# Value-output products kept in DRAM, weight chunks spread, and a reordered quantised feed-forward tile in a two-layer gated block

## What was changed

Three parts. The eight products of the first half are stored to a DRAM tensor (`keep`, on SyncE's queue) and loaded again in the second half (`bring`, on GpSimd's queue), so that `wout`, `wout_high` and `wout_low` run in the first half alone; `wout_high` of a run waits until the stores of the run before have landed. The sign chunks go in fives instead of sixes over runs 9 to 15, the first three of a run before its slots and the other two in the slots 16 to 20, and the weights of the next run are now issued ahead of the chunks. In the feed-forward tile the maximum is taken block by block behind each product, the scaling goes from VectorE to ScalarE, and the rounding of the next inputs and the statistics move behind the first and second block.

```diff
@@ -158,6 +158,7 @@
...
     RUNS = 2 * PAIRS
+    kept_m = nc.dram_tensor("wout_parts", (PAIRS, 2, DC, 2 * D), F32).ap()
@@ -195,7 +196,7 @@
...
         signs = sb("ffn_signs", [128, CW], BF16)
-        FIRST_SUM, FIRST_SIGN, EACH = 1, PAIRS + 1, 6
+        FIRST_SUM, EACH_SUM, FIRST_SIGN, EACH_SIGN = 1, 6, PAIRS + 1, 5
...
@@ -224,6 +226,7 @@
...
         ITEMS = 2 * HB
+        SCALE_AT, SIGN_AT = (ITEMS, ITEMS + 2), (ITEMS + 2, ITEMS + 4)
@@ -241,9 +244,10 @@
...
-        def chunks_of(n, first):
-            return range(max(0, (n - first) * EACH), max(0, min(len(chunks), (n - first + 1) * EACH)))
+        def chunks_of(n, again):
+            first, each = (FIRST_SIGN, EACH_SIGN) if again else (FIRST_SUM, EACH_SUM)
+            return range(max(0, (n - first) * each), max(0, min(len(chunks), (n - first + 1) * each)))
@@ -294,32 +298,41 @@
...
                         load_chunk(1)
-                    for c in chunks_of(n, FIRST_SUM):
+                    for c in chunks_of(n, False):
...
                             load_chunk(c + 2)
-                    if n == FIRST_SUM + -(-len(chunks) // EACH) - 1:
+                    if n == FIRST_SUM + -(-len(chunks) // EACH_SUM) - 1:
...
-                def refill_signs(n):
-                    for c in chunks_of(n, FIRST_SIGN):
+                def refill_signs(n, which):
+                    for c in chunks_of(n, True)[which]:
...
+                def keep(n):
+                    sp.wait_ge(m_low, 2 * n + 2)
+                    for i, m in enumerate((mh, ml)):
+                        sp.dma_start(kept_m[n, i], m[:].rearrange("p h d -> p (h d)").bitcast(F32)).then_inc(m_out, 16)
...
                     refill_sums(n - 1)
-                    refill_signs(n - 1)
+                    refill_signs(n - 2, slice(3, None))
                     if n == RUNS:
+                        refill_signs(n - 1, slice(0, None))
...
                         core.load_packed(sp, x_mid, 0)
+                    if n <= PAIRS + 1:
+                        keep(n - 2)
@@ -328,6 +341,7 @@
...
                         load_chunk(1)
+                    refill_signs(n - 1, slice(0, 3))
@@ -396,6 +410,13 @@
...
+                def bring(n):
+                    pool.wait_ge(m_out, 32 * PAIRS)
+                    pool.wait_ge(o_psum, n * HB)
+                    for i, m in enumerate((mh, ml)):
+                        pool.dma_start(m[:].rearrange("p h d -> p (h d)"),
+                                       kept_m[n - PAIRS, i].bitcast(F32R)).then_inc(m_in, 16)
@@ -408,6 +429,8 @@
...
                         rotate(1, range(HB))
+                    if n >= PAIRS:
+                        bring(n)
@@ -528,7 +551,7 @@
...
                         pe.wait_ge(v_low, n * HB + b)
-                    else:
+                    elif n < PAIRS:
@@ -538,8 +561,10 @@
...
                     pe.wait_ge(v_low, n * HB + b + 1)
-                    if b == 0:
+                    if b == 0 and n < PAIRS:
                         pe.wait_ge(m_low, n * 2 + 2)
+                    elif b == 0:
+                        pe.wait_ge(m_in, 32 * (n - PAIRS + 1))
@@ -585,10 +610,12 @@
...
                         pe.wait_ge(kv_low, n // PAIRS * HB + HB)
-                    wout(n, 0)
+                    if n < PAIRS:
+                        wout(n, 0)
...
                     widen(n, 3, 0)
-                    wout(n, 1)
+                    if n < PAIRS:
+                        wout(n, 1)
@@ -657,6 +684,8 @@
...
                     act.wait_ge(m_psum, n * 2 + h + 1)
+                    if n:
+                        act.wait_ge(m_out, 32 * n)
@@ -668,10 +697,10 @@
...
-                    for first, again in ((FIRST_SUM, False), (FIRST_SIGN, True)):
-                        if k >= len(chunks_of(n, first)):
+                    for again in (False, True):
+                        if k >= len(chunks_of(n, again)):
                             continue
-                        c = chunks_of(n, first)[k]
+                        c = chunks_of(n, again)[k]
@@ -683,14 +712,19 @@
...
                 def pair(n):
+                    summing = len(chunks_of(n, False)) > 0
                     chunk(n, 0)
-                    chunk(n, 1)
+                    if summing:
+                        chunk(n, 1)
                     high(n, 2)
-                    chunk(n, 2)
+                    chunk(n, 2 if summing else 1)
                     high(n, 3)
-                    chunk(n, 3)
-                    chunk(n, 4)
-                    chunk(n, 5)
+                    if summing:
+                        chunk(n, 3)
+                        chunk(n, 4)
+                        chunk(n, 5)
+                    else:
+                        chunk(n, 2)
@@ -704,7 +738,8 @@
...
                     qk_high(n, 0)
-                    wout_high(n, 0)
+                    if n < PAIRS:
+                        wout_high(n, 0)
@@ -713,7 +748,7 @@
...
                                            accum_out=sums[:, s % 4:s % 4 + 1]).then_inc(s_exp, 1)
-                        if s == 0:
+                        if s == 0 and n < PAIRS:
@@ -731,6 +766,8 @@
...
                                      ).then_inc(t_out, 1)
+                        if s in SCALE_AT and not summing:
+                            chunk(n, 3 + SCALE_AT.index(s))
@@ -828,9 +865,9 @@
...
                 def chunk(n, k):
-                    if k >= len(chunks_of(n, FIRST_SIGN)):
+                    if k >= len(chunks_of(n, True)):
                         return
-                    c = chunks_of(n, FIRST_SIGN)[k]
+                    c = chunks_of(n, True)[k]
@@ -909,7 +943,7 @@
...
                             rope(n, 3, 1 + WIDEN_LAST.index(s))
-                        if s in (MIX - 2, MIX - 1):
+                        if s in (MIX - 2, MIX - 1) and n < PAIRS:
@@ -929,6 +963,8 @@
...
                             scale()
+                        if s in SIGN_AT:
+                            chunk(n, 3 + SIGN_AT.index(s))
...
@@ -1157,6 +1195,12 @@
...
+                def scaled(t):
+                    n, par = rows_of_tile(t), t % 2
+                    act.wait_ge(h_small, t * 3 + 2)
+                    act.activation(h[0:n, par, :], h[0:n, par, :], ACT.Identity, bias=rnd[0:n, 0:1],
+                                   scale=hinv[0:n, par:par + 1]).then_inc(h_mul, 1)
@@ -1179,6 +1223,7 @@
...
                     widen(t, NC - 1)
+                    scaled(t)
@@ -1207,23 +1252,23 @@
...
-                def widen(t):
-                    n = rows_of_tile(t)
-                    dve.wait_ge(scales, 2 * t + 2)
-                    for c in range(NC):
-                        cs = slice(c * 512, (c + 1) * 512)
-                        dve.wait_ge(u_psum, t * NC + c + 1)
-                        dve.wait_ge(g_out, t * NC + c + 1)
-                        dve.scalar_tensor_tensor(out=h[0:n, t % 2, cs], in0=ps[0:n, 2 + c % 2, :],
-                                                 scalar=uscale[0:n, t:t + 1], in1=h[0:n, t % 2, cs],
-                                                 op0=ALU.mult, op1=ALU.mult).then_inc(u_out, 1)
-                def quantise(t):
+                def widen(t, c):
+                    n, par = rows_of_tile(t), t % 2
+                    cs = slice(c * 512, (c + 1) * 512)
+                    dve.wait_ge(u_psum, t * NC + c + 1)
+                    dve.wait_ge(g_out, t * NC + c + 1)
+                    dve.scalar_tensor_tensor(out=h[0:n, par, cs], in0=ps[0:n, 2 + c % 2, :],
+                                             scalar=uscale[0:n, t:t + 1], in1=h[0:n, par, cs],
+                                             op0=ALU.mult, op1=ALU.mult).then_inc(u_out, 1)
+                    dve.wait_ge(u_out, t * NC + c + 1)
+                    dve.tensor_reduce(hpart[0:n, par, c:c + 1], h[0:n, par, cs], AX.X, ALU.max,
+                                      apply_absolute_value=True).then_inc(h_part, 1)
+                def h_scales(t):
...
                     k = slice(par, par + 1)
-                    dve.wait_ge(u_out, t * NC + NC)
-                    dve.tensor_reduce(hmax[0:n, k], h[0:n, par, :], AX.X, ALU.max,
-                                      apply_absolute_value=True).then_inc(h_max, 1)
+                    dve.wait_ge(h_part, t * NC + NC)
+                    dve.tensor_reduce(hmax[0:n, k], hpart[0:n, par, :], AX.X, ALU.max).then_inc(h_max, 1)
@@ -1231,9 +1276,9 @@
...
                                       ALU.mult).then_inc(h_small, 1)
-                    dve.wait_ge(h_small, t * 3 + 3)
-                    dve.tensor_scalar(h[0:n, par, :], h[0:n, par, :], hinv[0:n, k], ROUND,
-                                      ALU.mult, ALU.add).then_inc(h_mul, 1)
+                def h_quantise(t):
+                    n, par = rows_of_tile(t), t % 2
@@ -1246,6 +1291,12 @@
...
+                def batch_stats(g, half):
+                    dve.wait_ge(core.rows_in[g], 16 * GB)
+                    for b in range(2):
```

(28 more changed lines are left out.)

## What the kernel has to compute

```python
# x: (16, 100, 512), context: (16, 361, 128), 16 heads of 128 (heads are taken in pairs)
q_hk = (hidden_q @ Wq.T).reshape(Bv, Sv, H, K)
q_big = apply_rope(einsum('bshk,hkq->bshq', q_hk, w_kc_q))
q_r = einsum('bshq,hqr->bhsr', q_big, W_qr)
k_r = einsum('bld,hdr->bhlr', kv_r, W_kr)
attn = softmax(einsum('bhsr,bhlr->bhsl', q_r, k_r))
ctx_c = einsum('bhsl,bld->bhsd', attn, kv_r)
ctx_lat = einsum('bhsd,hkd->bhsk', ctx_c, w_kc_kv)      # kernel: w_kc_kv and Wo multiplied first
return ctx @ Wo.T
# ...
# FFN: gate, up and down weights are turned to signs
scale = mean(abs(w)) + EPS; wq = clip(round(w / scale), -1, 1)
s = max(abs(x), axis=-1) / 127 + EPS; xq = clip(round(x / s), -128, 127)
y = einsum('bsi,oi->bso', xq, wq) * xs * ws
return qlinear(silu(qlinear(x, w_gate)) * qlinear(x, w_up), w_down)
# then a causal attention and a mixture of seven experts and a shared one
```

## Where the time went without the edit

| what | value |
|---|---|
| time, median of 3 (lowest to highest) | 2133.57 us (2132.03 to 2138.41) |
| profiled execution, its span | 2135.03 us, 2133.3 us |
| busy share: PE, weight load, DVE, ACT, POOL | 88%, 69%, 66%, 45%, 32% |
| latent attention, first half (68 to 614 us): PE, DVE busy | 520.0, 396.4 of 546.0 us |
| latent attention, second half (614 to 1080 us): PE, DVE busy | 415.9, 347.3 of 466.0 us |
| feed-forward (1080 to 1310 us): PE, DVE, ACT busy | 165.1, 149.7, 69.5 of 230.0 us |
| one run without chunks (split of weights at 441.79, next at 502.58 us) | 60.8 us |
| five runs with sign chunks (splits at 655.86 and 990.65 us) | 334.8 us, 67.0 us each |
| DMA issue to landing: chunk of 384 KB, 1024 KB, weights of 1856 KB | 3.3, 5.1, 7.6 us |
| feed-forward, one usual gap of PE behind DVE (at 1170.5 us), the longest | 2.80 us, 15.1 us |

### One profiled run, no edit

One profiled execution on the slowest core, in us unless ns is written; L12 is line 12 of the kernel. 1 busy time (PEld: TensorE's weight loads), 2 busy tenths in 40 slices (PEclk: granted clock), 3 DMA queues, 4 the chain that ended last, 5 costly groups with the idle time before them and its releaser, 6 DMA issues. The chain is left out here.

```text
span 2133.3 us, 31242 instructions
## 1 busy us (share of the span) xinstructions
PE 1870.0 (88%) x11258; PEld 1465.9 (69%) x11258; DVE 1414.6 (66%) x2782; ACT 950.9 (45%) x2029; POOL 676.3 (32%) x628
## 2 busy tenths in 40 slices
PE   4899999999889888988967857899867889999997
PEld 4677777777677667766744423566545789999996
DVE  5776776777777876778666675477654535666664
ACT  3444444444434433443333322555424236666664
POOL 4323212225412231223110130232221464665653
PEclk9999999999999999999989988799978999999999
DMA  4022221120112332121060000000013247777774
GB/s 193 16 81 79 80 78 38 49 79 31 51 57 81 125 103 76 40 87 51 1 250 24 30 24 31 18 2 1 1 56 119 84 100 204 236 237 235 234 235 91
DMA packets 52397, 192.38 MB, mean 90 GB/s; under 512 B 7678, under 2 KB 11902, under 8 KB 41494
## 3 DMA queue, kind: packets, MB, share of 16 engines
q1 hardware_dynamic: 40550, 167.01, 22.1%
q0 software_dynamic: 11408, 23.37, 5.8%
q10 hardware_dynamic: 288, 0.00, 0.0%
HBM read 156.99 MB, written 33.36 MB: 89 GB/s over the span
## 5 line engine op out<-in xcount | busy, mean ns | idle before, releaser
L359 POOL TENSOR_TENSOR la_q_roped<-la_q_roped 128x400 f32<-128x400 f32 x128 | 136.2, 1085 | 698.4 <-DVE la_q_roped L808 698.3
L713 ACT ACTIVATE la_probs<-banks,la_minus_max 100x361 f32<-100x361 f32 x256 | 144.4, 564 | 195.6 <-DVE la_minus_max L901 195.6
L808 DVE TENSOR_TENSOR la_q_roped<-banks,la_rope_q 128x400 f32<-128x400 f32 x384 | 197.4, 566 | 19.6 <-PE banks L469 9.8
L2041 DVE TENSOR_TENSOR ex_weights_low<-ex_raw_weights,ex_weights_high 128x2048 fp32r<-128x2048 f32 x60 | 137.6, 2293 | 52.3 <-ACT ex_weights_high L1936 51.9
L523 PEld LDWEIGHTS banks<-identity,la_probs 100*121 100x121 f32 x768 | 113.4, 185 | 71.3 <-DVE la_probs L908 48.9
L908 DVE TENSOR_SCALAR la_probs<-la_probs,la_rsum 100x361 f32<-100x361 f32 x256 | 149.3, 583 | 9.1
L901 DVE TENSOR_REDUCE la_minus_max<-banks 100x1 f32<-100x361 f32 x256 | 135.1, 528 | 25.9 <-PE banks L514 19.3
L534 PE MATMUL banks<-la_probs_t,la_kv_rows 121*128 121x200 f32 x768 | 151.4, 333 | 0.0
L1088 PE MATMUL banks<-qf_sign_weights,qf_x_quant_t 128*128 128x512 bf16 (+1 forms) x416 | 106.1, 408 | 50.5 <-DVE qf_hidden L1217 48.4
L523 PE MATMUL banks<-identity,la_probs 100*121 100x100 f32 x768 | 126.5, 273 | 21.6 <-DVE la_probs L908 18.4
L2308 POOL TENSOR_TENSOR ex_g_low<-ex_g,ex_g_high 128x256 fp32r<-128x256 f32 (+1 forms) x104 | 86.6, 949 | 181.4 <-ACT ex_g_high L1980 181.0
(11 more groups left out here) (334 smaller groups left out, 5308.2 us busy)
## 6 DMA issues: line engine op xcount, KB each, us to landing
ex_raw_weights<-w_exp SPq DMA_DIRECT2D x60, 1024.0 KB, 5.1
la_weights<-w_pack SPq DMA_DIRECT2D x15, 1856.0 KB, 7.6
la_kv_turned<-w_ffn SPq DMA_DIRECT2D x30, 384.0 KB, 3.3
la_rope_k<-w_ffn SPq DMA_DIRECT2D x30, 384.0 KB, 3.4
qf_sign_weights<-ffn_signs SPq DMA_DIRECT2D x3, 2048.0 KB, 13.8
ffn_signs<-la_ffn_signs SPq DMA_DIRECT2D x30, 192.0 KB, 2.1
residual<-x SPq DMA_DIRECT2D x2, 2048.0 KB, 14.7
out<-ex_block_out POOLq DMA_DIRECT2D x13, 256.0 KB, 4.3
```

Source lines behind the costliest of these rows:

```text
L359: pool.tensor_tensor(roped[:, h, 0, c, :], roped[:, h, 0, c, :], roped[:, h, 1, 1 - c, :], ALU.add).then_inc(b_add, 1)
L713: act.activation(prob[:, s % 4, 0:L], ps[0:S, s % 2, 0:L], ACT.Exp, bias=nmax[:, s % 4:s % 4 + 1], accum_out=sums[:, s % 4:s % 4 + 1]).the ...
L808: dve.tensor_tensor(roped[:, h, v, c, :].rearrange("p (b s) -> p b s", b=GB), ps[:, B_BANKS[k % 2], 0:NT].rearrange("p (b s) -> p b s", b=GB),
L2041: dve.tensor_tensor(wl[:, m, :], raw[:, m, :], wh[:, m, :].bitcast(F32), ALU.subtract).then_inc(w_low[m], 1)
```

## Timing with the edit

Run time went down by 2.8%.

| what | before | after |
|---|---|---|
| time, median (lowest to highest) | 2133.83 us (2132.03 to 2138.41) | 2073.76 us (2071.27 to 2075.8) |
| ratio of the times, 95% interval | | 0.9715 [0.9696, 0.9733] |
| span of the profiled execution | 2133.3 us | 2073.8 us |
| latent attention, first half, to the split of weights of run 8 | 576.4 us | 589.7 us: 13.3 longer |
| latent attention, second half, to the first instruction of GpSimd in the feed-forward stage | 515.0 us | 499.3 us: 15.7 shorter |

The stage limits are starts of GpSimd's instructions in the traces: 576.40, 1091.40 and 1333.03 us before, 589.71, 1089.05 and 1274.05 us after. The kernel is 60 us faster, and the feed-forward stage alone accounts for it; the two halves of latent attention cancel.

A forecast was written before the change was run, and what follows sets the result against it. TensorE was taken as the nearly full engine in all stages touched. Terms: 35 + 15 + 18 - 15 = 53 us less, from 2133.6 to about 2081 us, put at 2084 us as gaps seldom close wholly; range 2060 to 2112 us.

The forecast's parts named there:

- The feed-forward stage was to give 35 us: Feed-forward: taking work out of VectorE's chain ahead of its gate-times-up product recovers 35 of TensorE's 48.4 us idle.
- Nearly 4 us were to leave this chain: Feed-forward tile: spreading the maximum and moving the scaling to ScalarE takes nearly 4 us off VectorE's chain; usual gap 2.8 us.
- The one gap of 15.1 us: Feed-forward: the one gap of 15 us, where GpSimd's weight split slows VectorE, stays in part.
- The first half was to lose 15 us: Latent attention, first half: ScalarE waits for late-queued product stores to land, 3 us in each of five pairs, 15 us lost.
- The second half was to give 33 us: Latent attention, second half: 15 us from dropping the value-output products and 18 us from fewer sign chunks ahead of ScalarE.
- 15 from the products: Second half: value-output products go, 21 us of TensorE in eight pairs, partly in a gap they filled; 15 us taken.
- 18 from chunks: Second half: with three sign chunks instead of six ahead, ScalarE copies the rank in time; 18 us from waits and longer pairs.

The follow-up runs named there:

- run 8: Not a follow-up: a numbered run inside the kernel's latent attention; its split of weights marks the first half's end, 576.4 us before, 589.7 us after.
- run 10: Not a follow-up: a numbered run inside latent attention's second half; after the full change, six loads of rows (1.5 MB) stand ahead of its weights.

## Afterwards

### Why the prediction held, and which of its steps missed

The kernel went from 2133.8 to 2073.8 us, 60 us, where 2084 us and a range of 2060 to 2112 us had been forecast. The main cause is the feed-forward part, in which VectorE's maximum, scaling and rounding no longer stand ahead of its next product of gate and up: with it alone, and the latent attention of before, the kernel took 2073.6 us, the same as with everything. The stage fell from 241.6 to 185.0 us.

- **The feed-forward stage was to give 35 us; it gave 57.** The mechanism was right: TensorE waited 48.4 us behind VectorE's product of gate and up, since the maximum, the scaling and the rounding of the tile before stood ahead of it. Nearly 4 us were to leave this chain, and did: from the addition of the tile before to the first product it was 6.3 us and is 2.4 us. But the forecast counted only part of the idle time, and nothing of what idling does to the matmuls that follow. The waits of the gate and up matmuls fell from 50.5 to 9.6 us, and PE busy time in the stage from 171.9 to 157.7 us, with a granted clock of 0.86 before and 0.93 after. Per tile: before, 2.8 us of gap in each, and in every second tile a granted clock of 0.89 and 13.3 us of PE busy instead of 11.6 us; after, 11.5 us per tile, all busy, at 1.00. The Trainium skill says in TensorE: Matmul & The Clock Gate, Part 1, that the slow level is the default and activity releases it. The traces agree as far as the granted clock of 0.89 was found only in tiles with the gap of 2.8 us, though every second tile with this gap showed 1.00 too.
- **The one gap of 15.1 us was to stay in part; about 4 us stayed.** Beside GpSimd's split of weights VectorE's work still takes longer (the rounding of 64x512 inputs took 3.36 us at 1218.6 us, that of 128x512 inputs 0.42 us in a usual tile), but the scaling, 4.84 us in that tile before, is now on ScalarE; in the 11.5 us stretch where the split falls TensorE was busy for 7.2 us. With the scaling put back on VectorE the kernel took 2087.3 us, 13.6 us more; the longest wait of the gate and up matmuls was then 7.9 us.
- **The first half was to lose 15 us to stores queued behind the last chunk; it lost 13 to 15.** TensorE waited for ScalarE's first exponentials for 16.8 us in five runs, before for 0.8 us. With the two stores issued ahead of the chunk loads the kernel took 2058.4 us, 15.4 us less, with the same bytes moved.
- **The second half was to give 33 us, 15 from the products and 18 from chunks; it gave 16.** ScalarE's copy of the queries of rank 64 did come in time, and TensorE's 25.4 us of waits for it went. But the change also put 1.86 MB of weights ahead of the sign chunks in the same queue, and the forecast had no term for it: in each run a chunk's signs then waited for the store of the ones before to land (7.3 us in run 10, where rows for the next stage stood ahead too), VectorE waited 20.3 us in all, and TensorE 21.2 us in the five longest of its waits behind it (7.83, 3.56, 3.97, 1.98 and 3.81 us). With the chunks put back ahead of the weights the kernel took 2057.7 us, 16.1 us less, and in its trace the second half was 36.2 us shorter than before the change: the 33 us were there, and the queue order took half of them back.
- **The products themselves were mis-sized.** Of the 21 us that TensorE was busy with eight products in the second half 15 were counted. In runs 11 to 13, with no wait of TensorE over 1.3 us in either, a run with the product computed took 62.8, 63.1 and 62.9 us, and one with it loaded 62.1, 62.8 and 62.0 us: 0.6 us a run, some 5 us for eight. That is an estimate, as the second kernel also had its sign chunks ahead of the weights. Storing and loading them cost far more as placed: with the products computed in both halves, and all else as changed, the kernel took 2046.9 us, 26.9 us less; 15.4 us of this is the place of the stores.

So it is in part luck that the sum was near, since two misses had opposite signs: 57 us instead of 35 from the feed-forward stage, and about 0 instead of 18 from latent attention. The chunk spreading by itself was under-sized: it is worth 26.7 us instead of 18 (2073.6 us without it, 2046.9 us with it, both without stored products and with the new feed-forward tile), and storing the products, as placed, took it all back. Left open is how the 11 us that go beyond the first half's 15 are shared between the 1 MB of loads and the place of the weights; a kernel with both stores and chunks placed first was not run. If both gains added up it would take 2073.8 - 15.4 - 16.1 = 2042 us, an estimate, which is not above the 2046.9 us of the kernel that computes the products twice. So it is not shown that keeping the products must lose; shown is that it lost in this queue order.

### What to carry to other kernels

A gap of TensorE can cost more than its own length, as matmuls may run at a lower granted clock after it: compare a tile at clock 1.00 with one at 0.89 before pricing it (here 2.8 us of gap and another 1.7 us in every second tile). Trading a computation for a DRAM round trip needs the price of the computation in its place, here 0.6 us a run and not its 2.7 us of busy time, and the landing of what the next step waits for: follow each wait on a transfer to all that stands ahead of it in its queue. When queue order changes, read the waits for every transfer behind the one moved, small ones first, as a 192 KB store here stood behind 1.86 MB.

### What the runs showed of the hardware that was not expected

- In the first half, where no load of products runs, the loads of weights took 10.0 us in the median from issue to landing after the change, with the two stores of products right ahead of them in the queue, and 7.6 us with the stores ahead of the chunk loads; before the change it was 7.4 us.
- A sign store of 192 KB landed after 2.1 us in the median, but after 9.6 us at most with the weights and 1.5 MB of rows ahead of it and the products beside it, 6.7 us at most without the products, and 3.3 us at most with the chunks first.
- At an unchanged gap of 2.8 us the granted clock of the feed-forward tiles alternated between 0.89 and 1.00, tile by tile; at a gap of 0.55 us it was 1.00 in five tiles out of five. Why it alternates, no run shows.
